# A vision tower on one core: linear attention in two parts of chunks, and expert rows turned by VectorE

## The diff under test

The 17 chunks are split into a part of 8 and a part of 9. The Gram blocks of the first sets are made in the batch turns, whose loop is unrolled, with their key masks on ScalarE; the way through memory goes by parts, and the normed tokens go to device memory and come back before the outputs. VectorE solves part one, then part two; the transfers, the weights and the state steps of part one come ahead of those of part two. In part one ScalarE masks the state and makes the value rows; in part two the weights' matmuls are 128 columns wide and make the values' products too. The norm factors of the outputs are made in three groups of chunks, and the second set of output blocks is turned behind the first two output products. In the expert stage VectorE turns the rows in blocks of 32 by 32, with loads in four pieces and the weights' rows reordered to match, ScalarE issues the loads (five for a tile), the hidden values go through device memory, and W3 of a tile comes two tiles after its W1.

```diff
-KB = 8
+KB = 4
 LAG = 2
 HALVES = ((0, NC // 2), (NC // 2, NC - NC // 2))
+NA, NB = HALVES[0][1], HALVES[1][1]
+VA = NA // 2
...
+GROUPS = ((0, NA, 0, 0), (NA, 6, 1, 0), (NA + 6, NB - 6, 1, 6))
+
+
+def sums_in(c):
+
+    if c < NA + 4:
+        return (c, 2 * (c - NA), 2 * (c - NA) + 1)
+    return (c,)
...
+            def grams_out(s, p, groups):
+
+                c, n = HALVES[p]
+                sp.wait_ge(gp_taken, 5 * s + groups)
+                for j in range(4):
+                    sp.dma_start(gram[p][4 * s + j].rearrange("h r x -> r h x"),
+                                 gram_staged(s)[32 * j:32 * j + 32, :, c:c + n].rearrange("p h c t -> p h (c t)")
+                                 ).then_inc(gp_stored[p][s % 2], 16)
+
             for b in range(B):
                 if b + 3 < B:
                     reload_x(fixed(b + 3))
                 sp.wait_ge(taken, 7 * b + 7)
                 sp.dma_start(betaL[b * NH:(b + 1) * NH, 0:T], bet[b % 2][0:NH, :]).then_inc(brelay[b % 2], 16)
+                sp.wait_ge(x1_ready, b + 1)
+                sp.dma_start(h_kept[:, TT * b:TT * (b + 1), :], h[:, TT * b:TT * (b + 1), :]).then_inc(h_saved, 16)
+                if b >= 3:
+                    grams_out((b - 3) // 2, (b - 3) % 2, 2 if b % 2 else 5)
...
+            sp.wait_ge(gp_taken, 5 * NS - 5)
+            for s in range(NS - 1):
+                grams_in(s, 0)
+            grams_out(NS - 2, 1, 5)
+            grams_out(NS - 1, 0, 2)
+            grams_in(NS - 1, 0)
+            grams_out(NS - 1, 1, 5)
             for s in range(NS):
-                sp.wait_ge(gp_taken, 5 * s + 5)
-                for j in range(4):
-                    sp.dma_start(gram[4 * s + j].rearrange("h r x -> r h x"),
-                                 staged[s % 2][32 * j:32 * j + 32].rearrange("p h c t -> p h (c t)")
-                                 ).then_inc(gp_stored[s % 2], 16)
-                if s:
-                    grams_in(s - 1)
-            grams_in(NS - 1)
-            sp.wait_ge(ap_loaded, 16 * NS)
+                grams_in(s, 1)
...
+            def hidden_out(j):
+                sp.wait_ge(hidB_ready, j.n + 1)
+                sp.dma_start(hid_rows[j.place], hidB[:, j.slot, :]).then_inc(hid_stored, 16)
+
+            def hidden_in(j):
+                sp.wait_ge(hid_stored, 16 * j.n + 16)
+                for q in range(4):
+                    sp.dma_start(raw[32 * q:32 * q + 32, j.place, :].rearrange("q (i x) -> q i x", i=4),
+                                 hid_rows[j.place, :, P * q:P * (q + 1)].rearrange("(i q) x -> q i x", i=4)
+                                 ).then_inc(raw_loaded[j.place], 16)
...
+            def gram_out(s, units, bank=0):
+
+                if s == 2 and 0 in units:
+                    for p in range(2):
+                        act.wait_ge(gp_stored[p][0], 64)
+                for k in units:
+                    c, n = 4 * k, min(4, NC - 4 * k)
+                    act.wait_ge(gp_done, 5 * s + k + 1)
+                    nc.scalar.copy(gram_staged(s)[:, :, c:c + n, :].rearrange("p h c t -> p c h t"),
+                                   ps[:, bank + (5 * s + k) % 2, 0:n * P].rearrange("p (c h t) -> p c h t", c=n, h=HG)
+                                   ).then_inc(gp_taken, 1)
...
+            def turn(b, prev, old, number=0):
                 if old is not None:
                     for n in range(3):
                         unit_in(old, n)
                 if b is not None:
                     mix_front(b)
+                gram_out(*gram_groups(number, 0), 6)
+                if 4 <= number < 2 * NS + 1:
+                    key_blocks(act, nc.scalar.mul, number - 4, range(HG)).then_inc(kbd_act, 1)
                 if old is not None:
                     for n in range(3, 6):
                         unit_in(old, n)
                     beta_out(old)
                     for n in range(6):
                         unit_out(old, n)
+                gram_out(*gram_groups(number, 1), 6)
...
+            def state_masked(c):
+
+                act.wait_ge(b_done, c + 1)
+                for r in range(HG // 2):
+                    last = nc.scalar.mul(
+                        SBD.rearrange("p (s j) (r d) -> p j s r d", s=NS, d=HD)[:, :, :, r],
+                        ps[:, 4:8, 0:2 * P].rearrange("p j (s r d) -> p j s r d", s=NS, d=HD)[:, :, :, r],
+                        mask4[:, r, 0:1])
+                last.then_inc(s_act, 1)
...
+            weights_of(0, range(4))
+            act.wait_ge(vc_loaded, 16 * NS)
+            act.wait_ge(wk_done, 2)
+            value_rows(0)
+            value_rows(1)
+            for c in range(NA):
+                updates_out(c)
+                state_masked(c)
+                if c + 2 < VA:
+                    value_rows(c + 2)
+            weights_of(1, range(2))
+            for c in range(NA, NC):
+                updates_out(c)
                 act.wait_ge(u_ready, 2 * c + 2)
-                if c >= 2:
-                    act.wait_ge(osum_ready, c - 1)
-                nc.scalar.activation(sqo[c % 2].rearrange("p s h d -> p s (h d)"), UOc[:, :, c, :], ACT.Square
-                                     ).then_inc(osq_ready, 1)
-
-            act.wait_ge(ov_ready, 1)
-            nc.scalar.activation(oy, osum, ACT.Ln).then_inc(act_step, 1)
-            act.wait_ge(act_step, 4)
-            nc.scalar.activation(oy, oy, ACT.Exp, scale=-0.5).then_inc(ov_near, 1)
-            for s in range(NS):
-                for k in range(5 * s, 5 * s + 5):
-                    c, n = 4 * (k % 5), min(4, NC - 4 * (k % 5))
-                    act.wait_ge(ot_done, k + 1)
-                    nc.scalar.copy(oT[:, 4 * s:4 * s + 4, c * CH:(c + n) * CH].rearrange("p j (c t) -> p c j t", t=CH),
-                                   ps[:, 2 + k % 2, 0:n * P].rearrange("p (c j r) -> p c j r", c=n, j=4)[:, :, :, CH:]
-                                   ).then_inc(ot_taken, 1)
+                for m, n in enumerate(sums_in(c)):
+                    squared(n, sums_to(c) + m)
+                if c == NA + 4:
+                    output_near(0)
+                if c == NA + 7:
+                    output_near(1)
+
+            output_near(2)
...
+            def load_tile(j):
+                row = act.value_load(row_i[0:1, ds(j.n, 1)], min_val=0, max_val=E * REGION - P)
+                for q in range(4):
+                    act.dma_start(xs[32 * q:32 * q + 32, j.slot, :, :],
+                                 expert_in[ds(row, P), C // 4 * q:C // 4 * (q + 1)].rearrange("(i r) k -> r i k", i=4)
+                                 ).then_inc(xs_loaded[j.slot], 16)
+                act.dma_start(ids[:, j.place, :], expert_in[ds(row, P), C:C + 2]).then_inc(xs_loaded[j.slot], 16)
 
             def silu(j):
                 act.wait_ge(up_ready, j.n + 1)
                 ge(act, hid_ready, j.n)
                 nc.scalar.activation(sil, ps[:, j.slot, :], ACT.Silu).then_inc(sil_ready, 1)
 
+            def side_by_side(j):
+                act.wait_ge(raw_loaded[j.place], 64 * j.quarter + 64)
+                nc.scalar.copy(hidT[:, j.slot, :].rearrange("p (c i r) -> p i c r", i=4, c=FJ),
+                               raw[:, j.place, :].rearrange("p (i c r) -> p i c r", i=4, c=FJ)).then_inc(hidT_ready, 1)
+
             def transposed_hidden(j):
-                act.wait_ge(ht_ready, j.n + 1)
-                ge(act, y2_ready, j.n - 1)
+                act.wait_ge(ht_ready, 1)
                 nc.scalar.copy(hidT[:, j.slot, :], ps[:, 5, :]).then_inc(hidT_ready, 1)
 
             def result(j):
@@ -941,27 +1111,35 @@
                 ge(act, ys_stored[j.slot], 16 * j.half)
                 nc.scalar.copy(ys[:, j.slot, :], ps[:, 6, 0:C]).then_inc(ys_ready, 1)
 
-            def turn(j, last, coming):
+            def turn(j, last, done, coming):
                 silu(j)
+                if coming is not None:
+                    act.wait_ge(xsT_ready, j.n + 2)
+                    load_tile(coming)
                 if last is not None:
-                    transposed_hidden(last)
-                if coming is not None:
-                    transposed_in(coming)
-                if last is not None:
-                    result(last)
-
-            transposed_in(fixed(0))
-            turn(fixed(0), None, fixed(1))
-            for n in range(1, 4):
-                turn(fixed(n), fixed(n - 1), fixed(n + 1))
+                    side_by_side(last)
+                if done is not None:
+                    result(done)
...
-            with dve.Fori(0, (B - PEEL) // 2) as i:
-                st.turn(base, i, 2 * per)
-                older, prev, one, two = around(i)
-                turn(one, prev, older)
-                turn(two, one, prev)
-            st.base, st.n = base + per * (B - PEEL), 0
             turn(None, fixed(B - 1), fixed(B - 2))
...
+            def triangle(p):
+
+                A, Pm, Y = AP[p][:, 0:CH], AP[p][:, CH:], YT[p]
```

(185 more changed lines are left out.)

767 lines of the change are left out of this document (437 added, 330 removed).

## The computation

```python
h = tok(x)                      # exp-weighted windowed token mixing, out product, layernorm
h = concat([cls_tok, h], axis=1)
h = h + attn(layernorm(h))      # below
h = h + ffn(layernorm(h))       # below

# attn: q, k, v = silu(short_conv(x @ W.T)) by heads, q and k over their norms
def step(S, inp):
    q_t, k_t, v_t, b_t = inp
    v_new = (v_t - jnp.einsum('bhd,bhdm->bhm', k_t, S)) * b_t[..., None]
    S = S + jnp.einsum('bhd,bhm->bhdm', k_t, v_new)
    o_t = jnp.einsum('bhd,bhdm->bhm', q_t, S)
    return (S, o_t)
o = o * jax.lax.rsqrt(jnp.mean(o * o, axis=-1, keepdims=True) + EPS) * o_norm_w
out = o @ Wo.T

# ffn: top 2 of x @ Wg.T, softmax over the two
hidden = silu(x @ W1[e].T) * (x @ W2[e].T)
out = sum over the two of prob * (hidden @ W3[e].T)
```

## Where the time went without the edit

| what | value |
|---|---|
| median of 3 runs | 906.13 us (901.3 to 910.67) |
| the profiled execution: its time, its span | 903.77 us, 902.0 us |
| PE busy | 564.0 us, 63% |
| DVE busy | 433.0 us, 48% |
| ACT busy | 285.6 us, 32% |
| POOL busy | 177.5 us, 20% |
| mean granted TensorE clock | 0.783 |
| moved by DMA | 64.63 MB, mean 72 GB/s |

### Profiler output for the unedited kernel

How to read it: one execution, slowest core, us unless ns; L and a number is a source line. 1 busy time by engine, 2 the same in 40 slices (tenths; PEclk the granted TensorE clock), 3 DMA queues, 4 the chain that set the end, 5 groups by cost and what they waited for, 6 DMA issues and landing times.

```text
span 902.0 us, 18868 instructions
## 1 busy us (share of the span) xinstructions
PE 564.0 (63%) x7188; PEld 399.9 (44%) x7189; DVE 433.0 (48%) x1037; ACT 285.6 (32%) x613; POOL 177.5 (20%) x214
## 2 busy tenths in 40 slices
PE   2876767756602150007666747860899999999960
PEld 1655555544502130006455536640466666666640
DVE  2598798868339996004444456654111111111106
ACT  1045555538803040007322223110233332333323
POOL 3222222110300000006333300464011111111112
PEclk9898999879955575557855559765799999999995
DMA  5000000000971026660000039322111111111107
GB/s 148 24 25 24 25 24 24 1 1 20 267 175 40 1 29 103 184 168 15 4 5 5 4 111 375 123 92 97 35 44 47 47 43 45 47 47 41 47 32 278
DMA packets 48804, 64.63 MB, mean 72 GB/s; under 512 B 7352, under 2 KB 38104, under 8 KB 48608
## 3 DMA queue, kind: packets, MB, share of 16 engines
q1 hardware_dynamic: 44128, 51.94, 20.0%
q0 software_dynamic: 3520, 9.49, 3.0%
q10 hardware_dynamic: 1088, 2.23, 1.2%
HBM read 37.49 MB, written 21.56 MB: 65 GB/s over the span
## 4 chain that ended last, share of the span: by engine, by line
PE 48%; DVE 20%; issue 11%; DMA 8%; SPq 6%; ACT 4%; POOL 1%; another core or an unknown queue 1%; DVEq 0%; POOLq 0%; ACTq 0%
PE ps L1752 16%; PE ps L1767 7%; DVE arena L1144 4%; DVE arena L1067 3%; PE ps L1501 3%; PE ps L1664 3%; PE ps L1628 2%; DMA arena<-arena 2%; PE ps L1470 2%; SPq L531 2%; PE ps L1650 2%; PE ps L1760 2%; PE ps L1610 2%; PE ps L1687 2%; ACT arena L449 2%
## 5 line engine op out<-in xcount | busy, mean ns | idle before, releaser
L1752 PE MATMUL ps<-arena 128*128 x320 | 153.6, 604 | 1.1 <-ACT arena L927 1.1
L1417 DVE TENSOR_TENSOR pair_id<-other,arena 128x1 uint32<-128x1 f32 x40 | 6.4, 159 | 182.2 <-DMA pair_out<-arena,pair_id 182.1
L702 POOL DMA_INDIRECT pair_out<-arena,pair_id x40 | 38.5, 962 | 213.0 <-ACT arena L942 210.0
L1752 PEld LDWEIGHTS ps<-arena 128*128 128x128 f32 x320 | 58.7, 194 | 44.1 <-issue 42.1
L1767 PE MATMUL ps<-arena 128*128 x320 | 75.8, 380 | 0.8 <-ACT arena L937 0.8
L1610 PE MATMUL ps<-arena 64*32 64x64 f32 x1088 | 17.1, 244 | 84.1 <-DVE arena L1221 76.3
L1067 DVE SCALAR_TENSOR_TENSOR arena<-arena,taps 128x257 f32<-128x257 f32 x144 | 64.2, 514 | 10.2 <-ACT arena L749 10.2
L1767 PEld LDWEIGHTS ps<-arena 128*128 128x128 f32 x320 | 57.8, 190 | 7.7 <-issue 1.5
L1501 PE MATMUL ps<-arena 128*128 128x257 f32 (+1 forms) x192 | 53.9, 426 | 5.3 <-ACT arena L738 4.9
L1610 PEld LDWEIGHTS ps<-arena 64*32 64x32 f32 x1088 | 13.3, 115 | 88.2 <-issue 88.1
L670 POOL TENSOR_SCALAR arena<-arena,minus 128x256 f32<-128x256 f32 x17 | 15.9, 952 | 161.5 <-DMA arena<-arena 158.1
(11 more groups left out here) (211 smaller groups left out, 1096.5 us busy)
## 6 DMA issues: line engine op xcount, KB each, us to landing
arena<-in_W SPq DMA_DIRECT2D x24, 512.0 KB, 9.3
arena<-expert_in SPq DMA_DIRECT2D x40, 129.0 KB, 2.0
gram<-arena SPq DMA_DIRECT2D x16, 272.0 KB, 5.6
arena<-gram SPq DMA_DIRECT2D x4, 1088.0 KB, 10.6
arena<-pair_out SPq DMA_DIRECT2D x8, 512.0 KB, 6.8
v_rows<-arena SPq DMA_DIRECT2D x16, 136.0 KB, 3.0
k_rows<-arena SPq DMA_DIRECT2D x16, 136.0 KB, 4.1
arena<-arena ACTq DMA_DIRECT2D x8, 272.0 KB
```

Of the source, the lines that this page charges most:

```text
L702: nc.gpsimd.indirect_dma_start(out=pair_out, out_offset=bass.IndirectOffsetOnAxis(ap=pair_id[:, j.slot:j.slot + 1], axis=0), in_=ys[:, j.s ...
L1752: last = mm(ps[:, bank + j.slot, :], xsT[:, j.slot, c * P:(c + 1) * P], w[:, ds(e, 1), c, :].rearrange("p o f -> p (o f)"), start=(c == 0) ...
```

## Forecast, written ahead of the run

It took mid-kernel stages waiting for one another as the bound, and TensorE's pace in the expert stage. 906 - 25 - 65 - 8 - 18 - 5 = 785 us, with collisions 795 us, range 760 to 845.

## Timing with the edit

Change in run time: -14.5%.

| | before | after |
|---|---|---|
| median in the comparison (10 runs each) | 905.7 us | 773.76 us (769.02 to 779.65) |
| ratio after / before | | 0.8548, 95% interval 0.8508 to 0.8589 |
| the profiled execution: its time, its span | 903.77, 902.0 us | 773.62, 771.8 us |
| DVE busy | 433.0 us, 48% | 471.3 us, 61% |
| mean granted clock | 0.783 | 0.832 |

The account below looks back on a forecast made before the run.

Parts of the forecast that it names:

- overlap in the attention stage: Attention stage: half the solve, some 40 us, and most of 56 us of transfers hidden, solve 8 us dearer; 65 us net.
- The solve starts earlier: Before the triangular solve: half the Gram work in batch turns and the memory round trip cut in two save 25 us.
- The step about the loop: Batch loop: unrolling may drop a 10.44 us stall between iterations, but ScalarE takes over key masks; 5 us net.
- Output products and router: After the attention stage: starting output products after five turned blocks, with norm factors made early, saves 8 us.
- The expert stage: Expert stage: 0.65 us of TensorE turns leave each tile, 26 us at best over 40 tiles; 18 us counted.
- The strongest way to the other side: Expert stage: ScalarE sets the pace at about 8 us a tile, overlap saves only 75 us: about 918 us; slower 0.03.
- collisions on the queues and on ScalarE: Whole kernel: some hidden work collides on transfer queues and ScalarE, raising the forecast from 785 to 795 us.

## Looking back

### Why the prediction was right, and which of its sizes and steps were off

The time, 773.76 us against 795 forecast and a range of 760 to 845, came mainly from the causes named. Two things were not as forecast: one cause was misread, and one saving stood in no term. Point by point:

**The main cause is overlap in the attention stage.** From the start of the triangular solve to the first turned output the kernel took 279.2 us, and takes 198.4 us now: 80.8 of the 130.2 us between the two profiled spans. What was moved out of the way is shown by putting it back. With VectorE taking in part one's weights only behind the whole solve, the kernel is 14.5 us slower (790.43 us); with the transfer of part one's inverse behind it as well, 37.0 us (815.17 us); with all inverses landed before the first weights, 50.2 us (828.02 us). In the trace of that last kernel the stretch from the solve to the first turned output is 252.0 us. So 53.6 of the 80.8 us are hidden solve, transfers and weights, with the same work done. The solve itself got dearer, as forecast, by 5.8 us where I had said 8: in that kernel both parts take from 235.3 to 331.1 us, against 262.7 to 352.7 before.

**The size of this term was off: I had said 65 us net.** The sum had no term for cheaper state steps, and it let ScalarE's masks slow those of part one. Weights and state steps from the first weights to the first turned output took 135.6 us before. In a kernel with all inverses landed first and the key and value rows loaded behind the solve (836.73 us) they take 496.5 - 372.5 = 124.0 us, 11.6 less. One kind of state matmul, which comes once in a chunk, shows how long a step takes. Its first and last chunk before, 15 steps apart, so 5.5 us a step:

```profile
448.95 0.31 PE L1650 MATMUL ps<-arena 64*32 64x64 f32 x1
...
531.93 0.31 PE L1650 MATMUL ps<-arena 64*32 64x64 f32 x1
```

In the changed kernel part one has 6 steps between these rows, again 5.5 us each, so ScalarE's masks neither slowed nor helped its steps to speak of:

```profile
335.49 0.92 PE L1945 MATMUL ps<-arena 64*32 64x64 f32 x42 [0.56 <-ACT arena L995]
...
368.77 0.92 PE L1945 MATMUL ps<-arena 64*32 64x64 f32 x42 [0.56 <-ACT arena L995]
```

Part two has 8 between these, 4.0 us each:

```profile
397.24 1.14 PE L1945 MATMUL ps<-arena 64*32 64x64 f32 x64
...
429.13 0.88 PE L1945 MATMUL ps<-arena 64*32 64x64 f32 x64
```

So the cheaper steps are those of part two, whose values' products are made by the wider weight matmuls; nine of them at 1.5 us less are some 14 us. The clock differs as well. These are windows over the state steps before and over those of part two; the mean granted clock is 0.50 (the lower level, 1.2 GHz) and 0.79, with TensorE busy for 60.35 of 88.80 us and for 28.66 of 32.60:

```profile
444.10:532.90 88.80, 60.35 (x3136) 49.78 (x3136) 42.15 (x112) 22.11 (x49) 27.57 (x30) 0.50 0.02 5
397.20:429.80 32.60, 28.66 (x1153) 24.12 (x1152) 26.06 (x56) 16.49 (x37) 0.00 (x0) 0.79 0.03 9
```

No run separates the fewer matmuls in a step from the higher clock. Loading the key and value rows before the solve ends adds 7.1 us by the traces (8.6, between 2 and 15, by the times). The 80.8 us are then 53.6 hidden, 7.1 from early rows, 11.6 from cheaper steps, and 14.3 from a transfer stretch that even with all put back is 39.3 us against 53.6 before, less 5.8 for the dearer solve. Of the 14.3 us, 10.3 lie ahead of the first transfer of the inverse on SyncE's queue: before, the key row loads there started 2.2 us after the solve and took 11.95 us to issue, with everything put back 3.77 us. Why their issues took longer before, and where the other 4 us went, stays open.

**The solve starts earlier.** I had said 25 us for Gram work and its way through memory, and 5 for the batch turns. Together it is 25.4 us. The last key masks start 4.8 us sooner (207.9 against 212.7), and from there to the solve it is 29.4 us in place of 50.0, so 20.6. Of these, 7.8 us are the last trip through memory itself, 13.3 us in place of 21.1; the rest lies in the Gram work, part of which is now done in the turns. The 25 was 4 us too much.

**The step about the loop was wrong though its sum was near.** I took a piece of 10.44 us, called issue on the chain, for a stall between iterations of the batch loop. It is GpSimd's wait for ScalarE: with the loop unrolled and nothing else changed, GpSimd still waits 10.01 and 10.02 us there. Unrolling alone is worth 10.3 us (900.72 us, ratio 0.9886, so 5 to 16), in small pieces: a turn takes 20.5 us in place of 22.5. The masks and Gram blocks put into the turns take half of it back: the last key masks start at 212.7 us before, at 203.1 with the loop unrolled alone, and at 207.9 in the changed kernel. The Trainium skill, in "Runtime: NRT & Kernel Launch", section "Instruction fetch mechanics", says that a taken branch can force a fetch of instructions and that unrolling is therefore preferred. The saving by unrolling agrees in direction; no run here shows that a fetch is what the loop cost.

**Output products and router.** I had said 8 us, and 2.8 us came. The first output product follows the first turned block after 4.3 us (440.0 - 435.7) and not 12.1 us (554.0 - 541.9), so the start gives the 8. Between that product and the first W1 of the expert stage it is then 85.6 us against 80.6, so 5 of them are given back. Where, in the interleaved turns or the single bank for the ranks, was not tried.

**The expert stage went as argued.** The 0.65 us of TensorE's turns are gone from each tile, 5.16 us against 5.82, and the matmuls run without a gap. I counted 18 us; with the old expert stage put into the changed kernel it is 16.4 us slower by the times (11 to 22). By the traces the stage alone is 22.9 us shorter, not 26, and the tail behind it 2.2 us longer. Outside its 40 tile times the stage has 8.0 us in place of 4.6, because W3 now waits for a trip through memory where the pipeline fills and drains. At the end of the stage this stands on the chain of the changed kernel:

```profile
728.00 2.03 DMA hid_rows<-arena
730.88 1.32 SPq L665
732.24 2.04 DMA arena<-hid_rows
```

In the steady part the same trip costs nothing, since W3 comes two tiles late. The Trainium skill, "VectorE: DVE Perf Modes", section "The three transpose paths", says that VectorE turns blocks of 32 by 32 only, where TensorE turns 128 by 128. By that, the blocks must still be put in place, which is what the four-piece loads and the trip do; this case's trace has 711 ns for one such turn of 128x512, on an engine that had time for it.

**The strongest way to the other side did not come.** I had named as the way to a slower kernel that ScalarE takes over the pace of the expert stage, at about 8 us a tile. Between 580 and 720 us TensorE is busy for all of 140.00 us. ScalarE is busy for 40.64 us of them, but its issuing of transfers is not in that number; one tile's issues are these:

```profile
596.52 1.87 ACTq L1090 DMA_DIRECT2D arena<-expert_in  x4
598.55 0.36 ACTq L1093 DMA_DIRECT2D arena<-expert_in  x1
```

With the three passes of a tile (0.60, 0.62 and 0.36 us) that is 3.8 us, under the 5.16 us of a tile.

**The total is nearer than its terms, and that is in part luck.** The attention stage gave 16 us more than its term, while Gram work and output products gave 10 us less than theirs. The 10 us that I had added for collisions on the queues and on ScalarE answer to no stretch that a run singled out.

### What to carry to other kernels

Where a stage on one engine is followed by its transfers and then by work of another engine, cut the data in two along an independent axis, even if the stage itself gets dearer: here 5.8 us more of solve went with 53.6 us of hiding. The early part's follow-up work on the busy engine must be put between its columns; left behind the solve it cost 14.5 us. Cutting work out of a chain of small steps pays too: nine steps took 4.0 us each in place of 5.5, at a higher granted clock too (0.79 against 0.50). Take turns off the engine that sets the pace only when the detour fits behind it, and count what the longer pipeline costs at the stage's edges: here 26 us by the tile became 23 for the stage, and 11 to 22 for the kernel. And before a piece called issue is named a stall, look at the same instruction's wait in the timeline.

### What the runs showed of the hardware that I had not expected

- The transfer of an inverse between layouts of the on-chip memory is slow for its size: with all inverses moved alone the windows show 132 GB/s over 33.8 us, though nothing else runs. Issuing alone takes most of that time, 27.31 us for 16 transfers on SyncE's queue and 28.83 us for 16 on ScalarE's.
- Four TensorE turns of 128x128 in a row take 0.44 us on the chain (the hidden values' turns in the kernel with the old expert stage), although the profile gives a single one a median of 273 ns: the duration of one is no price for a row of them.
- Traffic in the expert stage went from 45 to 152 GB/s (windows of both kernels) and the matmuls' pace was exactly that of their own pieces, 3.43 + 1.73 us.
